# Two attention layers on one core: attention products in column groups of 32 and at full height, with a new order of steps

### What does this kernel compute?

```python
xn  = layernorm(x) * w + b
q   = softmax(xn @ Wq + bq, over the features of a head)
k   = softmax(xn @ Wk + bk + mask, over the positions)
v   = (xn @ Wv + bv) * mask
att = einsum('bnhd,bnhl->bhdl', k, v)        # one small square per head
y   = einsum('bnhd,bhdl->bnhl', q, att)
scale, shift = split(silu(cond) @ W_emb + b_emb)
h   = layernorm(y) * (1 + scale) + shift
x   = x + silu(h) @ W_out + b_out
```

### What was edited?

Attention: G becomes 32, so `attend` makes four products per chunk and tile, for the squares on the diagonal alone, and each goes to its own quarter of PSUM's partitions. att_scale spreads each square over the 128 columns of its chunk and multiplies with a block mask of 128 by 128, so that att_e is block-diagonal; `attention_out` then needs one product of 128 rows per tile and chunk, with 132 or 136 columns. y comes out by tile, so the views of y lose their split in halves.

z: POOL makes a shift as well (two more instructions). DVE normalises tile 0, ACT tile 1, both straight to z + 256; z_high is a plain copy and z_low a plain subtraction.

Masks: the first two mask rows are loaded from the input as they are, spread over the partitions, and made into addends by DVE (first_mask_rows); the DRAM copy serves from item 2 on. m0r and m1r come two places later on ACT's queue, x of item 1 earlier; x of items 2 and 3 moves to SP's queue.

Order: SP stores item s-12 in step s and turns z_hi first; the lists of PE, DVE, ACT and POOL are new. The diff at its core:

```diff
-    G = 64
-    GROUPS = P // G
-    GH = [G // d for d in DH]
+    HC = [P // d for d in DH]
+    G = 32
...
+            for i in range(2):
+                load(m_row[i][:, :], mask0_row[i].partition_broadcast(P), m_row_in[i])
             load(m0c[:, :], mask0_col, vmask_in)
             load(m1c[:, :], mask1_col, vmask_in)
+            for b in range(2, 4):
+                load_sequences(b, 1)
...
+            mask_rows_to_dram()
+            for s in range(0, 44):
+                if s < 32:
+                    turn_z_high(item(s))
+                if s < 32:
+                    turn_z_low(item(s))
+                if s < 32:
+                    mask_row(item(s))
+                    later_loads(s)
+                if s >= 12:
+                    store(item(s - 12))
...
             load_sequence(0)
             load(ident[:, :], identity, ident_in)
+            load_sequence(1)
+            load(head_ind[:, :], indicators, ind_in)
             load(m0r[:, :], mask0_row, mask_in)
             load(m1r[:, :], mask1_row, mask_in)
-            load(head_ind[:, :], indicators, ind_in)
-            for b in range(1, 4):
-                load_sequence(b)
...
+            def x_normalise(a):
+                j, p = a.index, a.parity
+                act.wait_ge(x_shift_ready, j + 1)
+                if not a.first_two:
+                    act.wait_ge(z_lo_ready, j - 1)
+                nc.scalar.activation(part(z[p], 1), part(sequence_of(a), 1), ACT.Identity, scale=x_rstd[p][:, 1:2],
+                                     bias=x_shift[p][:, 1:2]).then_inc(z_ready[1], 1)
...
-                nc.scalar.activation(z_hi[p][:, :], z[p][:, :], ACT.Identity, bias=z_plus[:, 0:1]).then_inc(z_hi_ready, 1)
+                nc.scalar.activation(z_hi[p][:, :], z[p][:, :], ACT.Copy).then_inc(z_hi_ready, 1)
...
+            for s in range(8, 32):
+                if s == 20:
+                    out_weights_high(1)
                 exp_k_turned(item(s - 4))
                 condition(item(s - 8))
+                if s >= 10:
+                    g_high(item(s - 10))
+                normalise_y(item(s - 7))
                 half_tanh(item(s - 8))
+                x_normalise(item(s))
+                z_high(item(s))
                 scale_exp_k(item(s - 3))
+                exp_q_turned(item(s - 4))
                 exp_q(item(s - 3))
                 exp_k(item(s - 2))
+                if s == 10:
+                    k_weights_high(1)
                 v_masked(item(s - 2), 0)
+                v_masked(item(s - 2), 1)
...
                 pool.tensor_scalar(x_ve[p][:, :], x_mv[p][:, 1:2 * T:2], Z_SCALE ** -2, EPS * Z_SCALE ** -2, ALU.mult, ALU.add)\
+                    .then_inc(x_powered, 1)
+                pool.wait_ge(x_powered, 3 * j + 1)
+                pool.tensor_tensor(x_rstd[p][:, :], x_ve[p][:, :], neg_half[:, :], ALU.pow).then_inc(x_powered, 1)
+                pool.wait_ge(x_powered, 3 * j + 2)
+                pool.tensor_tensor(x_nm[p][:, :], x_mv[p][:, 0:2 * T:2], x_rstd[p][:, :], ALU.mult).then_inc(x_powered, 1)
+                pool.wait_ge(x_powered, 3 * j + 3)
+                pool.tensor_scalar(x_shift[p][:, :], x_nm[p][:, :], -1.0, Z_SCALE, ALU.mult, ALU.add).then_inc(x_shift_ready, 1)
...
+            for s in range(14, 34):
+                normalise_y(item(s - 8))
+                y_scale_and_shift(item(s - 7))
+                add_out_bias(item(s - 10))
                 if s < 32:
+                    x_scale_and_shift(item(s))
...
+            def first_mask_rows():
+                for i in range(2):
+                    dve.wait_ge(m_row_in[i], 16)
+                    vec.tensor_scalar(m_row[i][:, :], m_row[i][:, :], -1.0, MASK0 * QKV_SCALE, ALU.add, ALU.mult)\
+                       .then_inc(first_masks_made, 1)
...
-                for t in range(T):
-                    last = vec.tensor_scalar(part(z[p], t), part(sequence_of(a), t), x_mv[p][:, 2 * t:2 * t + 1],
-                                             x_rstd[p][:, t:t + 1], ALU.subtract, ALU.mult)
-                last.then_inc(z_ready, 1)
+                vec.tensor_scalar(part(z[p], 0), part(sequence_of(a), 0), x_rstd[p][:, 0:1], x_shift[p][:, 0:1],
+                                  ALU.mult, ALU.add).then_inc(z_ready[0], 1)
...
-                vec.scalar_tensor_tensor(z_lo[p][:, :], z[p][:, :], Z_SCALE, z_hi[p][:, :], ALU.add, ALU.subtract)\
-                   .then_inc(z_lo_ready, 1)
+                vec.tensor_tensor(z_lo[p][:, :], z[p][:, :], z_hi[p][:, :], ALU.subtract).then_inc(z_lo_ready, 1)
...
+                for c in range(C):
+                    att = part(ps_att, c, G)
+                    if l == 0:
+                        last = vec.scalar_tensor_tensor(scaled[:, c], att.unsqueeze(1).to_broadcast([P, P // G, G]),
+                                                        k_rsum[p][:, c:c + 1], mask, ALU.mult, ALU.mult)
+                    else:
+                        heads = G // DH[l]
+                        last = vec.tensor_tensor(
+                            scaled[:, c].rearrange("p (r h) d -> p r h d", h=heads),
+                            att.rearrange("p (h d) -> p h d", d=DH[l]).unsqueeze(1).to_broadcast([P, P // G, heads, DH[l]]),
+                            mask.rearrange("p (r h) d -> p r h d", h=heads), ALU.mult)
...
             fold_columns(0)
             x_statistics(item(0))
             x_aggregate(item(0))
+            x_statistics(item(1))
+            x_normalise(item(0))
+            x_aggregate(item(1))
             mask_rows()
+            z_low(item(0))
+            x_normalise(item(1))
             k_weights(0)
             qv_bias_row(0)
+            value_masks()
+            qv_weights(0)
             x_statistics(item(2))
+            first_mask_rows()
+            z_low(item(1))
+            qv_weights_low(0)
             x_aggregate(item(2))
+            x_statistics(item(3))
             k_weights_low(0)
...
+            for s in range(13, 32):
                 k_shift(item(s - 3))
+                residual(item(s - 12))
+                x_statistics(item(s))
+                if s == 26:
+                    out_weights_low(1)
+                y_divide(item(s - 6))
                 att_scale(item(s - 5))
+                x_aggregate(item(s))
+                gate(item(s - 10))
+                g_low(item(s - 11))
                 z_low(item(s - 1))
                 y_statistics(item(s - 6))
                 q_maximum(item(s - 3))
+                x_normalise(item(s))
+                q_shift(item(s - 3))
+                y_aggregate(item(s - 6))
                 k_sums(item(s - 3))
+                if s == 17:
                     qv_weights_low(1)
+                y_sums(item(s - 5))
...
                 for t in range(T):
                     for c in range(C):
-                        for r in range(GROUPS):
-                            at = r * BANK + (t * C + c) * E
-                            last = mm(ps_y[:, at:at + E], eq_t[p][r * G:(r + 1) * G, c * S + t * P:c * S + (t + 1) * P],
-                                      att_e[l][p][r * G:(r + 1) * G, c * E:(c + 1) * E], start=True, stop=True)
+                        last = mm(ps_y[:, t * BANK + c * E:t * BANK + (c + 1) * E], eq_t[p][:, c * S + t * P:c * S + (t + 1) * P],
+                                  part(att_e[l][p], c, E), start=True, stop=True)
...
             for s in range(10, 31):
-                y_read(s - 5)
-                attention_out(item(s - 4))
-                attend(item(s - 3))
                 exp_k_read(s - 3)
                 project_out(item(s - 10))
+                attend(item(s - 3))
                 turned_y_read(s - 7)
                 turn_exp_q(item(s - 3))
                 project_qv(item(s - 1), 0)
...
                 exp_q_read(s - 3)
                 turn_y(item(s - 6))
                 project_k(item(s))
+                y_read(s - 4)
+                attention_out(item(s - 3))
```

More of the change, by code:

```diff
@@ L1193, in _ @@
+            x_aggregate(item(8))
+            out_weights_low(0)
             z_low(item(7))
             y_statistics(item(2))
[L1195 removed]
             q_maximum(item(5))
+            x_normalise(item(8))
+            q_shift(item(5))
+            y_aggregate(item(2))
             k_sums(item(5))
[L1198 to L1215 removed]
+            y_sums(item(3))
@@ new lines, in _ @@
+            k_shift(item(6))
+            x_statistics(item(9))
+            y_divide(item(3))
+            att_scale(item(4))
+            gate(item(0))
+            x_aggregate(item(9))
+            y_statistics(item(3))
+            z_low(item(8))
+            y_aggregate(item(3))
+            q_maximum(item(6))
+            x_normalise(item(9))
+            q_shift(item(6))
+            k_sums(item(6))
+            y_sums(item(4))
+            k_shift(item(7))
+            x_statistics(item(10))
@@ new lines, in _ @@
+            y_divide(item(4))
+            att_scale(item(5))
+            x_aggregate(item(10))
```

(77 more changed lines are left out.)

491 lines of the change are left out of this document (192 added, 299 removed).

### What does the profiler show before the change?

One profiled execution on the slowest core, in us unless ns is written; L12 is line 12 of the kernel. 1 busy time (PEld: TensorE's weight loads), 2 busy tenths in 40 slices (PEclk: granted clock), 3 DMA queues, 4 the chain that ended last, 5 costly groups with the idle time before them and its releaser, 6 DMA issues.

```text
span 305.9 us, 8521 instructions
## 1 busy us (share of the span) xinstructions
PE 287.3 (94%) x2629; PEld 210.3 (69%) x2629; DVE 281.4 (92%) x850; ACT 234.2 (77%) x525; POOL 152.7 (50%) x268
## 2 busy tenths in 40 slices
PE   8388999999999999999999999999999999999665
PEld 3145666677777777777777777777777777777553
DVE  3967899999989999999999999999999999888985
ACT  1426347698998888888898989998889988888760
POOL 1220202335555555666655655555556665564774
PEclk9869999999999999999999999999999999999998
DMA  7499856553222222211221222232222222711224
GB/s 222 134 252 264 197 130 168 128 155 56 55 53 54 55 51 49 48 39 43 55 53 37 55 54 51 54 56 51 51 43 50 52 40 54 239 36 38 70 69 139
DMA packets 51485, 26.73 MB, mean 87 GB/s; under 512 B 36656, under 2 KB 49648, under 8 KB 51440
## 3 DMA queue, kind: packets, MB, share of 16 engines
q1 hardware_dynamic: 50000, 25.03, 33.6%
q10 hardware_dynamic: 1440, 1.15, 1.1%
HBM read 13.55 MB, written 4.23 MB: 58 GB/s over the span
## 4 chain that ended last, share of the span: by engine, by line
PE 85%; DVE 6%; DMA 3%; issue 2%; ACT 1%; ACTq 0%; SPq 0%; DVEq 0%
PE ps_qv L1395 25%; PE ps_eo L1428 14%; PE ps_k L1375 14%; PE ps_y L1483 11%; PE ps_att L1467 6%; PE ps_qy L1439 5%; PE ps_eo L1409 4%; PE ps_qy L1450 4%; DMA m1r<-in_mask_row 2%; DMA zt_hi<-z_hi 2%; PE ps_k L1428 1%; DVE w_raw L817 1%; DVE g_lo L1094 1%; PE ps_y L1333 1%; DVE z_lo L944 1%
## 5 line engine op out<-in xcount | busy, mean ns | idle before, releaser
L719 POOL TENSOR_TENSOR x_plus<-x_all,row_b 128x512 f32<-128x512 f32 x32 | 43.2, 1354 | 53.5 <-DVE x_all L1102 53.5
L1395 PE MATMUL ps_qv<-w_hi,zt_hi 128*128 128x512 f16 x128 | 49.0, 383 | 0.0
L1395 PE MATMUL ps_qv<-w_lo,zt_hi 128*128 128x512 f16 x128 | 48.9, 382 | 0.0
L1395 PE MATMUL ps_qv<-w_hi,zt_lo 128*128 128x512 f16 x128 | 48.8, 381 | 0.0
L679 POOL TENSOR_SCALAR x_ve<-x_mv 128x2 f32<-128x2 f32 x32 | 6.2, 193 | 75.5 <-DVE x_mv L921 75.3
L1375 PE MATMUL ps_k<-zt_hi,w_hi 128*128 128x256 f16 x128 | 35.4, 277 | 7.9 <-DVE w_lo L830 5.9
L1428 PE MATMUL ps_eo<-wo_hi,g_hi 128*128 128x256 f16 x120 | 33.4, 278 | 3.7 <-DVE x_all L1102 2.4
L1483 PEld LDWEIGHTS ps_y<-att_e,eq_t 64*128 64x128 f32 x512 | 31.1, 187 | 7.0 <-issue 7.0
L1483 PE MATMUL ps_y<-att_e,eq_t 64*128 64x66 f32 (+1 forms) x512 | 35.6, 278 | 0.3 <-DVE att_e L1022 0.3
L408 ACT ACTIVATE ek<-k_neg,k_neg_max 128x256 f32<-128x256 f32 x64 | 31.6, 497 | 5.1 <-DVE k_neg_max L956 5.1
L1375 PE MATMUL ps_k<-zt_hi,w_lo 128*128 128x256 f16 x128 | 35.5, 277 | 0.0
(11 more groups left out here) (101 smaller groups left out, 755.1 us busy)
## 6 DMA issues: line engine op xcount, KB each, us to landing
m_row<-mask_rows SPq DMA_DIRECT2D x32, 128.0 KB, 3.3
out<-x_all SPq DMA_DIRECT2D x16, 256.0 KB, 2.2
wemb<-in_w_emb SPq DMA_DIRECT2D x2, 1024.0 KB, 7.1
w_raw<-in_w_in SPq DMA_DIRECT2D x2, 768.0 KB, 5.2
x_all<-in_x SPq DMA_DIRECT2D x3, 512.0 KB, 5.2
x_all<-in_x SPq DMA_DIRECT2D x2, 768.0 KB, 6.3
x_all<-in_x ACTq DMA_DIRECT2D x4, 256.0 KB, 5.9
row_b<-in_rows SPq DMA_DIRECT2D x2, 384.0 KB, 6.3
```

Source lines behind the costliest of these rows:

```text
L719: pool.tensor_tensor(x_plus[p][:, :].rearrange("p (t f) -> p t f", t=T), sequence_of(a).rearrange("p (t f) -> p t f", t=T), row_b[a.layer] ...
L1395: last = mm(part(ps_qv, t, BANK), zz[p][:, (t * C + c) * P:(t * C + c + 1) * P], w[l][:, c * W + D:(c + 1) * W], start=(n == 0), stop=(n = ...
```

### How long did it take before?

| | |
|---|---|
| median of 3 runs | 308.25 us (308.12 to 308.55) |
| the profiled execution's own time | 307.67 us |
| its span on the core | 305.9 us |
| granted TensorE clock, mean | 0.983 of full speed |
| busy: PE, DVE, ACT, POOL | 287.3, 281.4, 234.2, 152.7 us |

### What happened to the run time?

| | before | after |
|---|---|---|
| median | 308.19 us (4 runs) | 296.05 us (295.12 to 296.29, 4 runs) |
| profiled execution, span | 307.67, 305.9 us | 295.12, 293.1 us |
| granted TensorE clock, mean | 0.983 | 0.977 |

The account below looks back on a forecast made before the run. PE sets the middle, DVE 0.03 us per item behind. 25 steps at 0.19 less give 4.8, head 1.0, tail 0.5: 6.3 us less, 301.4 profiled, 302.0 us as median; range 296.0 to 308.5.

Parts of the forecast that it names:

- attention_out 0.92: PE, per item: 8 full-height instructions in place of 16 take 0.92 us, now 1.04; the entry of 0.10 goes.
- attend 0.40: PE, per item: 32 products in four column groups take 0.40 us, now 0.62; bounds 0.24 and 1.24.
- DVE 7.6 without what is late: DVE per step: 8.09 us less up to 0.51 of g_low's wait for POOL; 0.3 for late x_normalise makes 7.9.
- ACT at most 7.99: ACT per step: 7.51 plus 0.58 for half of x_normalise, less 0.10 for z_high; fits only without the wait ahead of eq_t.
- The stores and the moved loads: SP's queue: stores placed earlier and loads for items 2 and 3 taken from ACT cost nothing; uncovered, 0.5 us per issue slot.
- by the piece: Rival, chance 0.11: attend's 32 small products cost 1.24 us, the step 8.93, 323 us; decides from 0.018 us per start.
- ACT's wait: Rival, chance 0.07: ACT keeps its 0.61 us wait ahead of eq_t, 8.60 a step in layer 1, 310 us.
- The first rival: Chance 0.16: another engine takes over; g_low's collision or x_normalise's wait keeps DVE at 8.15 to 8.28 a step, 303.5 to 308.
- The last rival: Chance 0.08: head and attend at their better bounds, 4 us less in the head, 0.3 a step: 294 to 297.5.
- New neighbours: PE, per step: attend behind the out projection adds 0.10 entry, the turn of exp q behind attend 0.15 us.
- the tail, 0.5 forecast: End of the run: four attention blocks left, some off the chain, 0.5 us less, from 1.5 less to 1 more.
- the head, 1.0 forecast: Before the steps: first projection up to 1 us later, DVE 2.5 less work; net 1.0 less, from 4 less to 3 more.

Follow-up runs that it names:

- the runs above: Old tail lists of PE, DVE, ACT and POOL in the kernel after: 297.56 us; the new lists in the kernel before: 305.61 us.
- the run with another head: Kernel after with attend ahead of the out projection, and item 0's z, z_low and the k weights before item 1's x_statistics: 292.24 us, ratio 0.9468.
- The run with attend first: Kernel after with attend moved back ahead of the out projection in PE's loop, all else as changed: 294.25 us, ratio 0.9538.

### Why was the prediction off?

**Right.** PE sets the steps before and after. attention_out 0.92 (0.93 measured), without entry; attend 0.40 (0.39); DVE 7.6 without what is late (7.6 without the one-off); g_lo back near 0.68 because the new order keeps gate and g_low off x_plus; ACT at most 7.99 (7.78) with eq_t's wait gone. The stores and the moved loads cost nothing that shows in the steps, where PE is never idle. The rivals fell: by the piece (0.009 us each, where 0.018 was the point of decision), ACT's wait (0.0). The first rival is what the products alone do in the old order, so the forecast's reason against it, the order of DVE's steps, was the reason that counted. The last rival, head and attend at their better bounds (294 to 297.5), has the measured time and the 0.3 a step, but not by its own way: attend took 0.39 and not its bound, the head gave 1.9 and not 4.

**Wrong: "New neighbours".** The step added 0.10 for attend's entry behind the out projection and 0.15 for the turn behind attend, 0.25 in all; the trace shows 0.09 + 0.05 = 0.14. The 0.10 came from starts, the 0.15 from the chain's lengths, which run from end to end. In that view the same change of form shows up once, behind attend, and attend itself needs no more (0.39 in either place, above). Adding one from each view counts a part twice. Saved are 0.30 a step in place of 0.19; 25 x 0.11 = 2.7 us, all that the steps were off by (7.48 against 4.8). The 0.30 is that of layer 1; the steps without an out projection, items 6 to 10, win 0.36 each, and the last step loses 0.19.

**Mis-sized: the tail, 0.5 forecast, 3.4 measured.** The term held only four attention blocks, which were sized about right: from k of item 30 on, kernels with the same lists differ by 0 to about 1 us between the old products and the new. The lists are worth 1.5 to 2.7 us by the runs above, and they were counted at nothing, although the collision of g_lo with x_plus had been priced in the loop, and the tail has ten g_lo of its own.

**Mis-sized: the head, 1.0 forecast, 1.9 measured, by other ways than forecast.** The first projection was to come at 16 to 17 us, held by the masks; it came at 18.13, held by x. Chain of the kernel after, then DVE's timeline:

```profile
1.70 6.59 DMA x_all<-in_x
...
18.13 2.72 PE ps_qv L1455 x6
```

```profile
8.32 0.75 DVE L898 BATCH_NORM_STATS2 x_stats<-x_all 128x6 f32<-128x256 f32 x2 [3.70 <-DMA x_all<-in_x]
...
10.24 0.28 DVE L758 TENSOR_SCALAR m_add<-m0r 16x256 f32<-16x256 f32 x1 [0.69 <-DMA m1r<-in_mask_row]
```

DVE's list puts item 1's x_statistics ahead of item 0's z, so everything behind it waits till 8.3 us for item 1's x. DVE waits for the masks as well, till 10.24 (8.8 was forecast), but that wait is not in the chain. What made up for those 2.25 us lies on PE: between the first projection and k of item 6 PE works 41.73 of 42.50 us, before 44.04 of 46.63. Idle time fell by 1.8 and PE's own work by 2.3 (with the products alone, in the old order, it is 42.81, 1.2 less). With the old products and all else new it is 42.75 of 43.42 us: the idle time that went belongs to the new order and loads, and so does about half of what PE's own work lost (the mean granted clock is 0.97 in that stretch, 0.95 before). The prediction credited DVE's lighter load (2.5) and left out that PE's products get shorter in the head too. That the sum still came out near its 1.0 is luck: a wait that was longer than forecast, and a saving that the term didn't hold. The 0.9 that is left is also no more than executions differ by: in four other runs with this head, k of item 6 starts at 60.6 to 61.6 us (60.5 in the kernel after), in another with the old one at 63.2 (62.4 before). How much each edit of the order takes of the 1.8 was not tried; that the head hangs on PE from its first projection on is what the run with another head shows.

### What carries over to other kernels?

Where two forms of product follow one another, count a change of form in one view only, by starts or by the chain's ends, and put the whole sequence of a step side by side. When a faster engine brings a second one within a few per cent, the order in which that one meets its neighbours can decide as much as the edit: here the new products alone gave half of the gain, all the rest without them none. A collision found in the loop has to be looked for in the head and the tail as well.

### What did the runs show that was not expected?

Moving two instructions of DVE next to one of POOL cost as much as the whole change had won (12 us), since both g_lo and, later in the step, z met POOL's work. Which of the two engines is held depends on which starts first: where x_plus started 0.35 us ahead of g_lo the step took 9.03, where it started 0.09 behind it 7.96. And two other parts were worth little: the split of z at most 0.8 us, the mask rows nothing.

The run with attend first took 293.12 to 296.51 us, the widest spread of all. Its profiled execution, the longest, shows from 256.4 us on PE busy for 30.72 us at a mean granted clock of 0.89, the kernel after 29.33 at 0.95. That the tail is where its executions differ is not shown, since only this one was profiled. In both, PE stands idle for 1.1 and 1.7 us there, and the clock falls to its lower level for some of the last out projections.
